# Attention maxima spread by VectorE into a block-diagonal operand: two products of 512 columns in place of eight of 128

**Profiler page.** How to read it: one execution, slowest core, us unless ns; L and a number is a source line. 1 busy time by engine, 2 the same in 40 slices (tenths; PEclk the granted TensorE clock), 3 DMA queues, 4 the chain that set the end, 5 groups by cost and what they waited for, 6 DMA issues and landing times.

```text
span 751.8 us, 20701 instructions
## 1 busy us (share of the span) xinstructions
PE 682.7 (91%) x6795; PEld 593.0 (79%) x6796; DVE 402.0 (53%) x962; ACT 333.9 (44%) x648; POOL 349.9 (47%) x533
## 2 busy tenths in 40 slices
PE   5999999999999999985079999999999999999994
PEld 4888888888888888864068888888888888888883
DVE  4566686767777777753524444434443444444441
ACT  3466776766676766563032322322232233223320
POOL 3244558576675757566502334243333333333333
PEclk9999999999999999998579999999999999999998
DMA  5307265463718181713676364734536463233320
GB/s 174 118 20 264 71 222 174 177 220 123 259 65 325 37 309 46 271 68 87 154 238 197 57 211 65 215 52 93 181 50 213 86 190 49 46 54 56 51 30 3
DMA packets 54284, 100.02 MB, mean 133 GB/s; under 512 B 7352, under 2 KB 44480, under 8 KB 50624
## 3 DMA queue, kind: packets, MB, share of 16 engines
q1 hardware_dynamic: 28944, 71.29, 26.7%
q0 software_dynamic: 13440, 16.86, 13.3%
q10 hardware_dynamic: 11824, 10.86, 5.4%
HBM read 53.79 MB, written 46.24 MB: 133 GB/s over the span
## 4 chain that ended last, share of the span: by engine, by line
PE 82%; issue 5%; ACT 5%; DVE 3%; POOL 2%; DMA 2%; SPq 1%; ACTq 1%; POOLq 0%; DVEq 0%
PE PS L494 27%; PE PS L520 13%; PE PS L1301 5%; PE PS L1237 5%; PE PS L509 4%; PE PS L1271 4%; PE PS L1243 3%; PE PS L1308 3%; PE PS L1256 3%; PE PS L481 2%; PE PS L1294 2%; PE PS L1319 2%; PE PS L1391 1%; PE PS L1348 1%; DVE W L937 1%
## 5 line engine op out<-in xcount | busy, mean ns | idle before, releaser
L370 POOL DMA_INDIRECT out_dram<-V,META x72 | 111.6, 1550 | 239.5 <-issue 126.6
L494 PE MATMUL PS<-W,XST_high 128*128 x576 | 187.5, 407 | 0.0
L428 DVE TENSOR_TENSOR w_raw<-PS,w_raw 128x512 f32<-128x512 f32 x72 | 49.8, 692 | 187.3 <-ACT w_raw L403 187.3
L403 ACT ACTIVATE w_raw<-PS 128x512 f32<-128x512 f32 x72 | 43.0, 597 | 173.9 <-PE PS L494 173.9
L494 PEld LDWEIGHTS PS<-W,XST_high 128*128 128x128 f32 x576 | 103.8, 190 | 20.1
L494 PE MATMUL PS<-W,XST_low 128*128 x288 | 114.1, 396 | 0.0
L520 PE MATMUL PS<-W,HST_high 128*128 x576 | 111.6, 291 | 0.8 <-DVE V L443 0.8
L1110 ACT ACTIVATE AT<-PS,delta_col 128x1024 f32<-128x1024 f32 x64 | 71.4, 1116 | 55.2 <-PE PS L1256 54.3
L520 PEld LDWEIGHTS PS<-W,HST_high 128*128 128x128 f32 x576 | 88.2, 189 | 1.2 <-issue 1.0
L885 DVE TENSOR_REDUCE NM<-PS 128x8 f32<-128x1024 f32 x64 | 78.1, 1220 | 8.7 <-PE PS L1249 6.8
L520 PE MATMUL PS<-W,HST_low 128*128 x288 | 81.2, 282 | 0.0
(11 more groups left out here) (169 smaller groups left out, 1278.1 us busy)
## 6 DMA issues: line engine op xcount, KB each, us to landing
split_weights<-W SPq DMA_DIRECT2D x14, 1536.0 KB, 7.3
W<-split_weights SPq DMA_DIRECT2D x14, 1536.0 KB, 8.7
XP<-routed_rows ACTq DMA_DIRECT2D x72, 129.0 KB, 2.5
X<-in_x_dram SPq DMA_DIRECT2D x16, 256.0 KB, 3.4
w_raw<-in_L_ffn_w_gate_dram SPq DMA_DIRECT2D x8, 512.0 KB, 9.5
w_raw<-in_L_ffn_w_up_dram SPq DMA_DIRECT2D x8, 512.0 KB, 10.5
w_raw<-in_L_ffn_w_down_dram SPq DMA_DIRECT2D x8, 512.0 KB, 8.6
out_dram<-X SPq DMA_DIRECT2D x16, 256.0 KB
```

The lines of the kernel that those rows point to most:

```text
L370: pool.indirect_dma_start(out_by_token, bass.IndirectOffsetOnAxis(ap=META[:, t % TPI, 1:2].bitcast(U32), axis=0), YS[:, t % TPI, :], None, ...
L428: dve.tensor_tensor(HS[:, t % 2, :], bank(2 * (t % 2) + 1), SG[:, t % 2, :], ALU.mult).then_inc(h_ready, 1)
L494: ins = pe.matmul(bank(2 * (t % 2) + n), XST[a][:, t % 2, k * P:(k + 1) * P], W[:, bass.ds(w0 + (b * EW + (2 * k + n) * F), F)], start=(k ...
```

**Old kernel.**

- median of 3 runs: 752.73 us (752.26 to 753.38)
- profiled execution, its own time: 753.47 us
- its span: 751.8 us
- TensorE busy: 682.7 us (91%)
- VectorE busy: 402.0 us (53%)
- ScalarE busy: 333.9 us (44%)
- GpSimd busy: 349.9 us (47%)
- L885, VectorE, maxima 128x1024: 64 times, mean 1220 ns
- L1110, ScalarE, exponential 128x1024: 64 times, mean 1116 ns
- L1090, ScalarE, copy of turned maxima 64x128, from 100 to 250 us: 29 times, mean 267 ns

**Task.**

```python
def xcond(q, k, v, tau, delta, Wq, bq, Wk, bk, Wv, bv, Wo, bo):   # 16 heads of 16
    qh = (q @ Wq.T + bq).reshape(B, L, H, E)
    kh = (k @ Wk.T + bk).reshape(B, S, H, E)
    vh = (v @ Wv.T + bv).reshape(B, S, H, E)
    scale = 1.0 / np.sqrt(E).astype(np.float32)
    scores = jnp.einsum('blhe,bshe->bhls', qh, kh)
    scores = scores * tau[:, None, None, :] + delta[:, None, None, :]
    a = jax.nn.softmax(scale * scores, axis=-1)
    out = jnp.einsum('bhls,bshd->blhd', a, vh).reshape(B, L, D)
    return out @ Wo.T + bo

def ffn(x, router_w, w_gate, w_up, w_down):                        # 8 experts, H = 512
    xt = x.reshape(-1, D)
    topk_vals, topk_idx = jax.lax.top_k(xt @ router_w.T, 2)
    g = jax.nn.sigmoid(topk_vals)
    g = g / (g.sum(axis=-1, keepdims=True) + 1e-10)
    out = jnp.zeros_like(xt)
    for e in range(8):
        ge = jnp.sum(jnp.where(topk_idx == e, g, jnp.zeros_like(g)), axis=-1)
        h = jax.nn.silu(xt @ w_gate[e]) * (xt @ w_up[e])
        out = out + ge[:, None] * (h @ w_down[e])
    return out.reshape(B, S, D)

x = x + xcond(layernorm(x), ctx, ctx, tau[:, None], delta, ...)    # x: (32, 128, 256) float32
x = x + ffn(layernorm(x), router_w, w_gate, w_up, w_down)
```

**Change tried.** The selection matrix `sel` and the copy NMT are gone. In their place VectorE multiplies the turned maxima, repeated over four heads, by the mask `lane` (one where the partition's place in its group is i), and writes the block-diagonal operand `max_by_head` (64 partitions x 4 x 128). TensorE takes a product of it with ones: 512 columns for each of the two row groups. VectorE's operation stands between the statistics and their aggregation of the second layer norm (phases with even m) or between the reciprocal and the multiplication by it (odd m). A wait of ScalarE's copy of X2T on `max_ready` is new.

```diff
--- before.py
+++ after.py
@@ -137,10 +137,8 @@
         at += 4 * KC * D
         ONT = [W[:, at + n * KC * P:at + (n + 1) * KC * P].rearrange("p (k l) -> p k l", k=KC) for n in range(2)]
         at += 2 * KC * P
-        sel = W[:, at:at + G * P].rearrange("p (i s) -> p i s", i=G)
+        max_by_head = W[:, at:at + G * P].rearrange("p (i l) -> p i l", i=G)
         at += G * P
-        NMT = W[:, at:at + P]
-        at += P
         QB = sb("QB", [P, 2, KC, 2, UT])
         AT = sb("AT", [P, 2, 2, G * P])
         before = AT[:, 0, 0, 0:P]
@@ -807,7 +805,6 @@
                 mask(dve.tensor_reduce(lane[:, :], ident[:, :].rearrange("p (r i) -> p i r", i=PADH), AX.X, ALU.add))
                 dve.wait_ge(masks_step, 2)
                 mask(dve.tensor_reduce(odd_head[:, :], sixteens[:, :].rearrange("p (r n) -> p n r", n=2), AX.X, ALU.add))
-                mask(dve.tensor_copy(sel[:, :, :], lane[:, 0:G].unsqueeze(2).to_broadcast([P, G, P])))
 
             def weight_low(n):
                 dve.wait_ge(wt_rounded, n + 1)
@@ -832,7 +829,7 @@
                         weight_low(n)
                 if at_start(it, loc, SPI - 5):
                     dve.wait_ge(setup_in, 16 * N_SETUP)
-                    dve.wait_ge(masks_step, 4)
+                    dve.wait_ge(masks_step, 3)
                     mask(dve.tensor_copy(bv_rep[:, :, :], bv_col[:, :].unsqueeze(2).to_broadcast([P, KC, P])))
                     mask(dve.tensor_tensor(tau_by[:, :, :], tau_all[:, :].unsqueeze(1).to_broadcast([P, 2, NB]),
                                            odd_head[:, :].unsqueeze(2).to_broadcast([P, 2, NB]), ALU.mult))
@@ -853,6 +850,8 @@
                         dve.wait_ge(ln2_step, it * BPI * 3 + 3 * bl + 1)
                         pass_waits(dve)
                         dve.bn_stats(st2[:, :], xb).then_inc(ln2_step, 1)
+                    spread_max(it, loc // 2 - 1)
+                    if inside(it, BPI, bl, NB):
                         dve.wait_ge(ln2_step, it * BPI * 3 + 3 * bl + 2)
                         if inside(it, BPI, bl - 1, NB):
                             dve.wait_ge(ln2_rstd, it * BPI * 3 + 3 * bl)
@@ -905,6 +904,8 @@
                         if inside(it, BPI, bl - 1, NB):
                             dve.wait_ge(on_step, it * BPI * 2 + 2 * bl)
                         dve.reciprocal(rden[:, :], by_head[:, :, E]).then_inc(on_step, 1)
+                    spread_max(it, loc // 2)
+                    if inside(it, BPI, bl, NB):
                         dve.wait_ge(on_step, it * BPI * 2 + 2 * bl + 1)
                         if inside(it, BPI, bl - 1, NB):
                             dve.wait_ge(ot2_done, it * BPI + bl)
@@ -919,7 +920,7 @@
                     if inside(it, UPI, ul - 1, NU):
                         dve.wait_ge(s2_done, 2 * (it * PPI + 4 * ul))
                     if isinstance(it, int) and it * UPI + ul + 1 == 0:
-                        dve.wait_ge(masks_step, 6)
+                        dve.wait_ge(masks_step, 5)
                     for c in range(KC):
                         for n in range(2):
                             ts = tau_by[:, n, bass.ds(it * (UPI * UB) + UB * (ul + 1), UB)]
@@ -929,6 +930,14 @@
                                 scalar=bq_col[:, c:c + 1], in1=ts.unsqueeze(2).to_broadcast([P, UB, L]),
                                 op0=ALU.add, op1=ALU.mult)
                     ins.then_inc(pj_free, 1)
+
+            def spread_max(it, m):
+                if inside(it, PPI, m, NPH):
+                    rows = slice(2 * PADH * (m % 2), 2 * PADH * (m % 2 + 1))
+                    dve.wait_ge(max_turned, it * PPI + m + 1)
+                    dve.tensor_tensor(max_by_head[rows, :, :], bank(6)[rows, 0:P].unsqueeze(1).to_broadcast([2 * PADH, G, P]),
+                                      lane[rows, 0:G].unsqueeze(2).to_broadcast([2 * PADH, G, P]), ALU.mult
+                                      ).then_inc(max_ready, 1)
 
             def tokens_low(it, ul, n):
                 if inside(it, UPI, ul + 1, NU):
@@ -1081,18 +1090,12 @@
                     act.wait_ge(setup_weights, 16 * N_WEIGHTS)
                     act.activation(delta_r[:, :], delta_in[:, :], ACT.Copy).then_inc(delta_high, 1)
 
-                if loc % 2 == 0:
-                    m = loc // 2
-                    if inside(it, PPI, m - 1, NPH):
-                        h = (m - 1) % 2
-                        rows = slice(2 * PADH * h, 2 * PADH * (h + 1))
-                        act.wait_ge(max_turned, it * PPI + m)
-                        act.activation(NMT[rows, :], bank(6)[rows, 0:P], ACT.Copy).then_inc(max_ready, 1)
-
                 if j == 0:
                     bl = (loc - 12) // G
                     if inside(it, BPI, bl, NB):
                         act.wait_ge(x2t_turned, it * BPI + bl + 1)
+                        if inside(it, PPI, loc // 2 - 1, NPH):
+                            act.wait_ge(max_ready, it * PPI + loc // 2)
                         if inside(it, BPI, bl - 1, NB):
                             act.wait_ge(logits_done, it * BPI + bl)
                         act.activation(X2T[:, :, :].rearrange("p k l -> p (k l)"), bank(6)[:, P:P + KC * P], ACT.Copy
@@ -1251,12 +1254,9 @@
                                   start=False, stop=True).then_inc(s1_done, 1)
                 if old:
                     pe.wait_ge(max_ready, it * PPI + m)
-                    for i in range(G):
-                        for r in range(2):
-                            ins = pe.matmul(bank(2 + r)[:, i * P:(i + 1) * P], sel[group(m - 1, r), i, :],
-                                            NMT[group(m - 1, r), :], start=False, stop=(i == G - 1))
-                            if i == G - 1:
-                                ins.then_inc(s2_done, 1)
+                    for r in range(2):
+                        pe.matmul(bank(2 + r).rearrange("p (i l) -> p i l", i=G), ones_r[group(m - 1, r), :],
+                                  max_by_head[group(m - 1, r), :, :], start=False, stop=True).then_inc(s2_done, 1)
 
             def values(it, k):
 
@@ -1368,7 +1368,7 @@
                 if it == 0 and loc == 0:
                     fill(-1, UPI - 1, 7)
                     pe.wait_ge(wt_ready, 6)
-                    pe.wait_ge(masks_step, 5)
+                    pe.wait_ge(masks_step, 4)
                     for k in range(KC):
                         for n in range(2):
                             ins = pe.matmul(bank(7)[:, 0:D], bv_rep[:, k, :], WoT[n][:, k, :].bitcast(F32),
```

**Predicted.** The prediction took TensorE to bound the attention stage, 96.7 us busy out of 100. From 752.7 us it took off 19 us saved and added 6 us of new wait on VectorE, giving 740 us, range 730 to 752.

**Effect.** Slower: a run takes 1.3% more time than it did.

The kernel after took 762.94 us (median of 4 runs, 760.09 to 765.59) beside 753.06 us for the kernel before (4 runs, 752.26 to 754.09): a ratio of 1.013, with a 95% interval of 1.0081 to 1.0179. It is slower by about 10 us. The four runs of after are two near 760.4 us, at a mean granted clock of 0.972, and two near 765.4 us, at 0.963 and 0.964. The profiled execution is one of the first kind: 760.71 us, span 759.0 us, against a span of 751.8 us before, so a trace explains 7.2 us of the difference.

A forecast was written before the change was run, and what follows sets the result against it.

The forecast's parts named there:

- The saving: Attention phases: 0.2 us from the products plus 0.1 us of wait, together 0.3 us by 64 phases, 19 us.
- That TensorE bounds the stage, so what leaves its stream leaves the time: Attention stage: TensorE busy 96.7 of 100 us, so removed work should leave the time, unless VectorE becomes late.
- VectorE was forecast to be busy 85 of 100 us: Attention stage: one added 64x512 multiplication a phase, 0.68 us, raises VectorE from 71 to about 85 of 100.
- The saving of the products: Each attention phase: two products replace eight; 0.4 us less where the eight stood alone, 0.2 us as a mean.
- The wait ahead of the added maxima: TensorE's idle time at the eight products: 3.2 us in 30 phases, 0.1 us each, to be saved.
- VectorE's price: Once in four phases, multiplication ahead of QB and ONT's low part: projection waits 0.4 us more, 16 times, 6 us.
- The sentence on the other side: VectorE delays spread maxima or token parts 0.4 us every phase, 26 us, giving 760 us; slower was given 0.14.
- The sum: Whole kernel: 752.7 - 19 + 6 = 740 us, from the saving and VectorE's price.

**Why the prediction was wrong.**

The forecast was 740 us, faster, in a range of 730 to 752 us. The measured time is 762.94 us against 753.06 us before, slower by 1.3%. The step that failed is the price of VectorE's new operation, put at 6 us in one phase out of four; alone it made a phase 0.157 us longer, 10 us in 64, and it cost more than the products saved. The saving was also put too high: 0.3 us a phase forecast, and 0.083 us measured with the two products alone.

**The main cause.** VectorE's new multiplication of 64x512 elements takes 0.68 us in each of 64 phases, in an engine that works in order and whose other results TensorE soon waits for. That alone costs more than the products give. With this operation added to the kernel before, writing a tile that nobody reads, the kernel took 765.85 us against 754.66 us (1.0131). With the two products alone it took 747.96 us (0.9913). With the operation cut to a quarter of its elements, 0.29 us, and all else as in the change, it took 745.91 us (0.9889). With the operation moved ahead of the X addition and the statistics in every second phase it took 764.21 us (1.013), and the wait only moved. So the length of the operation is the cause, and not its place in those phases. The other phases' place was not varied.

**That TensorE bounds the stage, so what leaves its stream leaves the time.** This held as long as the others kept their distance. TensorE's busy time over 100 us fell from 96.7 to 94.3 us, as foreseen, but the stage got longer. VectorE was forecast to be busy 85 of 100 us; it was busy 79 and still set the pace in part of the phases. In every second phase it can add the projection's result to X only when TensorE has finished that projection, which is when TensorE starts the phase's score products. In one such phase of the trace, addition, statistics and multiplication ended 1.58 us after the first score products had started, and TensorE waited; in one of the kernel before, the eight products started 0.93 us after them. The quarter-length operation gave 14.8 us back while VectorE was still busy 77 of 100 us. So the busy share did not show this limit. The projection's wait for the low part of the attention output rose too, from 4.9 to 9.9 us, but in the middle of attention it lay only in phases that did not get longer.

**The saving of the products, 0.2 us a phase.** This term was right in direction and too large. With the two products alone, ScalarE still copying the maxima, the time from the first score product of a phase to the first value product ("from scores to values" below) fell by 0.13 us, and a phase by 0.083 us: 747.96 us in place of 754.66 us, and 6.1 us of span. The other 0.05 us went in the rest of the phase, in every fourth one, where TensorE came to wait for ScalarE's normalised tokens. The forecast read only when the added products would end and forgot what follows them. It took 0.23 us for two products of 512 columns from the chain of waits, which is the time until the chain goes on to the next products and not their length; the trace has 0.48 us for each. From the first of the added products to the first value product took 0.59 us with the eight where they stood alone, and 0.42 us with the two. The value products need all 128 rows. Behind eight short products their weight loads followed without a gap; behind the two long ones the weight load stands idle for 0.25 us in nearly every phase (15.5 us in 62). The Trainium skill, in "TensorE: Matmul & The Clock Gate", section "Part 3: Packing small matmuls — row/col tiling", states that a weight load overlaps with running products only where the row group differs. The gap fits that, since a load of 128 rows meets all four groups, but the "only" is not borne out here. Twelve projection products of 128 rows took 1.69 us in the kernel after, each 0.29 us with a load of 0.19 us, so loads and products of the same rows did overlap in these records, whose ends are modelled. Why the gap stands behind the long products is thus not shown.

**The wait ahead of the added maxima, 0.1 us a phase, forecast to disappear.** It did in the phases in which VectorE also writes QB, where ScalarE's copy had stood behind other work: from scores to values fell from 1.97 to 1.34 us. But in every second phase, where the multiplication stands behind the X addition and the statistics, it rose, from 1.49 to 2.08 us and from 1.67 to 1.83 us. Over the attention stage TensorE's products waited there for 2.8 us in 7 waits before, and for 5.5 us in 22 waits after. The 6.4 us that this term was to give were not there: the mean from scores to values was 1.645 us before and 1.649 us after, where the two products alone had brought it to 1.513 us. The multiplication took back 0.136 us a phase, 8.7 us.

**VectorE's price, 0.4 us once in four phases, 6 us.** The phases named were right and the size too: where VectorE also writes QB, the stretch from values to next scores rose from 3.67 to 4.03 us, by 0.36 us. The wait was another one, though. The forecast had the projection wait for the low part of the attention output; in these phases TensorE waited for QB itself, which VectorE writes behind the multiplication. And this was the only price in the sum. With the multiplication alone the loss was 0.11 us in these phases, but 0.14 and 0.37 us in the two with even m. The sentence on the other side, that VectorE at 0.4 us a phase gives 760 us, came close to the time, but by luck: its condition, a delay in every phase, did not hold, as one phase in four did not get longer at all, and the saving that it set against the delay was 19 us.

**The sum.** Per phase, the multiplication alone costs 0.157 us and the products alone save 0.083 us. Together that is 0.074 us, where the change measured 0.105 us. The rest, 0.03 us a phase, comes only when the two meet, since TensorE waits for the multiplication's result in the change and for nothing of it in the run with the multiplication alone; that this wait is the whole rest is an inference. In spans the halves agree better, 12.4 less 6.1 is 6.3 us against 7.2 us, but partly by chance: about 3 of the 12.4 us arose at the end of attention, where TensorE's clock fell to 1.2 GHz with the value products of two phases still to come (sixteen of them took 1.08 us in place of 0.64 us). The median of the change is a further 3 us above its profiled execution, since two of its four executions took 765 us at a mean clock of 0.963 and 0.964. An earlier fall of the clock would fit, but no trace of such an execution was taken, and whether the change makes it more frequent stays open.

The Trainium skill's page "VectorE: DVE Perf Modes", section "The TRN2 errata — SBUF-src ops pay a fixed extra latency per instruction", gives 691 ns for an addition of two fp32 tensors in SBUF with 512 elements a partition, and a formula from which I estimate 291 ns for 128 elements. This case measured 688 ns and 288 ns in the median for a multiplication that reads PSUM, and 689 ns where both operands were in SBUF. So the length of the operation was no surprise; what it did in VectorE's order was.

**What to carry to other kernels.**

Before moving work to an engine that shows idle time, list what the bottleneck engine takes from it in the same loop, and see how much slack each of these results has. Here 0.4 us more or less of one operation made 0.23 us a phase, though the engine was idle a fifth of the time. Pricing the new operation in one place of the loop is not enough; it has to be priced in each. When a reordering makes a wait vanish but leaves the time, look at the length of the operation and try a shorter one. And when small products are merged into long ones, look at the weight load behind them too.

**What the runs showed that I had not expected.**

The two products took longer in the faster kernels: 497 ns each in the mean in the kernel after, but 547 ns where ScalarE supplied the operand and 548 ns with the quarter-length multiplication. I can't say why; end times of products are modelled, and this may be no more than that.

VectorE's group Mb, 128x32 from two SBUF operands to bf16, took 921 ns in the mean before and 193 ns after. VectorE's multiplication of 64x512 elements took up to 1745 ns with both operands in SBUF, at a median of 689 ns, while the one that reads PSUM never took over 696 ns:

```profile
L972 DVE TENSOR_TENSOR Mb<-M 128x32 bf16<-128x32 f32 x8 | 7.4, 921 | 0.3
```

```profile
L981 DVE TENSOR_TENSOR Mb<-M 128x32 bf16<-128x32 f32 x8 | 1.5, 193 | 0.3
```

In one of the long cases, Mb ran from 219.75 to 220.92 us, while GpSimd worked on a 128x512 subtraction of SBUF operands from 219.57 to 220.87 us; and the multiplication of 1.75 us met two such operations of GpSimd. That the two engines hinder one another there was not tested. The shorter Mb takes 5.9 us off VectorE's busy time, which rose by only 26.4 us over the kernel although the multiplications take 43.6 us. I can't account for all of the rest; the records of back-to-back operations on VectorE overlap, by 0.08 us for example in the kernel after where one starts at 193.52 us and takes 0.42 us and the next starts at 193.86 us.
